# A larger row and two plain products in place of one magnitude, at one of sixteen steps of a pair sweep

**Profile.** One profiled execution on the slowest core, in us unless ns is written; L12 is line 12 of the kernel. 1 busy time (PEld: TensorE's weight loads), 2 busy tenths in 40 slices (PEclk: granted clock), 3 DMA queues, 4 the chain that ended last, 5 costly groups with the idle time before them and its releaser, 6 DMA issues.

```text
span 2651.2 us, 51733 instructions
## 1 busy us (share of the span) xinstructions
PE 2087.9 (79%) x15816; PEld 950.3 (36%) x15816; DVE 2424.0 (91%) x3856; ACT 2246.6 (85%) x2581; POOL 1509.6 (57%) x1194
## 2 busy tenths in 40 slices
PE   3777777687777777777777777779899998989577
PEld 2666665322222222222222222134444444444466
DVE  5999999699999999999999999979998998988566
ACT  2777776599999999999999999968888888887366
POOL 4566665799999999999999999601010111111000
PEclk8999999799999999999999999989999999999589
DMA  3010010344444444444444444499989998987301
GB/s 102 21 31 30 30 30 13 130 176 181 185 179 177 178 186 177 179 176 187 176 181 175 187 176 182 183 344 326 333 326 323 325 333 311 335 323 267 133 24 40
DMA packets 156320, 488.28 MB, mean 184 GB/s; under 512 B 18528, under 2 KB 44192, under 8 KB 155872
## 3 DMA queue, kind: packets, MB, share of 16 engines
q1 hardware_dynamic: 148976, 474.02, 47.7%
q0 software_dynamic: 4688, 12.83, 1.3%
q10 hardware_dynamic: 2592, 0.66, 0.1%
HBM read 252.32 MB, written 235.13 MB: 184 GB/s over the span
## 4 chain that ended last, share of the span: by engine, by line
ACT 35%; issue 22%; PE 17%; DVE 14%; DMA 8%; POOL 2%; ACTq 1%; DVEq 1%
ACT YG L741 13%; ACT ARENA L730 12%; PE PSUM L1063 6%; PE PSUM L1006 5%; DMA STATS<-skew 4%; DMA skew<-HT 4%; DVE ARENA L1228 3%; ACT YG L730 3%; ACT ARENA L753 2%; DVE YG L1287 2%; PE PSUM L1128 1%; DVE SM L1379 1%; DVE mx L1242 1%; ACT YG L769 1%; PE PSUM L1141 1%
## 5 line engine op out<-in xcount | busy, mean ns | idle before, releaser
L583 POOL TENSOR_TENSOR ARENA<-HT 128x2048 f32<-128x2048 f32 x256 | 921.5, 3628 | 52.8 <-PE PSUM L1022 52.3
L1022 PE MATMUL PSUM<-ARENA,W1T 128*64 128x512 f32 x3072 | 724.9, 602 | 212.8 <-ACT YG L741 205.0
L730 ACT ACTIVATE ARENA<-ARENA 128x2048 f32<-128x2048 f32 x384 | 886.2, 2577 | 6.4 <-POOL ARENA L583 6.4
L1379 DVE BATCH_NORM_STATS2 SM<-PSUM 128x6 f32<-128x512 f32 x1024 | 645.5, 686 | 15.5 <-PE PSUM L1022 11.1
L741 ACT ACTIVATE YG<-PSUM 128x1024 f32<-128x1024 f32 x320 | 539.8, 1687 | 1.9 <-DMA kept<-YG 1.8
L1022 PEld LDWEIGHTS PSUM<-ARENA,W1T 128*64 128x64 f32 x3072 | 190.7, 136 | 741.1 <-issue 628.7
L1366 DVE TENSOR_TENSOR ARENA<-HT,PSUM 128x2048 f32<-128x2048 f32 x128 | 291.1, 2274 | 0.0
L1022 PE MATMUL PSUM<-YG,W1T 128*64 128x512 f32 x1024 | 245.7, 600 | 53.7 <-ACT YG L741 53.7
L730 ACT ACTIVATE YG<-YG 128x2048 f32<-128x2048 f32 x128 | 281.2, 2586 | 0.0
L605 POOL DMA_DIRECT2D skew<-HT x32 | 17.8, 557 | 427.8 <-ACT HT L801 427.8
L583 POOL TENSOR_TENSOR YG<-HT 128x2048 f32<-128x2048 f32 x64 | 231.8, 3621 | 0.0
(11 more groups left out here) (257 smaller groups left out, 4023.6 us busy)
## 6 DMA issues: line engine op xcount, KB each, us to landing
kept<-YG SPq DMA_DIRECT2D x416, 512.0 KB, 2.6
MN<-kept SPq DMA_DIRECT2D x224, 512.0 KB, 5.7
ARENA<-kept SPq DMA_DIRECT2D x192, 512.0 KB, 6.0
ARENA<-in_adj_dram SPq DMA_DIRECT2D x32, 256.0 KB, 2.7
STATS<-skew POOLq DMA_DIRECT2D x32, 256.0 KB, 6.5
resid<-YG SPq DMA_DIRECT2D x32, 128.0 KB, 1.7
masks<-MN SPq DMA_DIRECT2D x1, 4096.0 KB, 11.2
H<-masks SPq DMA_DIRECT2D x32, 128.0 KB, 4.7
```

The source lines that it names most:

```text
L583: pool.tensor_tensor(pairs(PD[k % RING]), ahead(b, k), here(b, k), ALU.subtract).then_inc(diff_pool, 1)
L730: act.activation(PD[k % RING], PD[k % RING], ACT.Abs).then_inc(abs_a, 1)
L1022: ins = pe.matmul(lane(phase, k)[half * MID:(half + 1) * MID, c * 512:(c + 1) * 512], W1T[:, :], split[:, 2 * c:2 * c + 2, half, :], start ...
L1379: ins = dve.bn_stats(BNS[:, k * 12 + i * 6:k * 12 + i * 6 + 6], lane(phase, k)[:, i * 512:(i + 1) * 512])
```

**Starting point.**

| what | value |
|---|---|
| median of 3 runs | 2660.92 us (2652.39 to 2660.92) |
| the profiled execution | 2652.99 us, span 2651.2 us |
| busy over the whole span | PE 79%, DVE 91%, ACT 85%, POOL 57% |
| the first pair sweep | about 480 to 1690 us of the span, 32 graphs |
| from one graph to the next, in the sweep | 37.9 us |
| granted TensorE clock there | 1.00 |
| TensorE idle for a copy of ScalarE (L741), 800 to 1500 us | 151.5 us in 185 waits |

**Computes.**

```python
D = jnp.abs(x[:, :, None, :] - x[:, None, :, :])        # x: (32, 256, 128)
h = jnp.einsum('bijc,oc->bijo', D, W1) + b1             # W1: (64, 128)
m = jnp.mean(h, axis=(0, 1, 2))
v = jnp.mean((h - m) ** 2, axis=(0, 1, 2))
h = (h - m) / jnp.sqrt(v + EPS) * g1 + be1              # needs m and v of all graphs
```

**Modification.** At step 13 VectorE writes max(a, b) of the two rows where it wrote a - b, and ScalarE does nothing to it. TensorE uses |a - b| = 2 max(a, b) - a - b: eight products with -W1 on the rows themselves, taken from a per-graph copy of x at a fixed place (`HS`, loaded by a DMA once a graph), and four with 2 W1 on the maximum, all accumulated in the same area. The copies on VectorE go from steps 1, 6 and 11 to steps 1 and 9, and ScalarE makes eleven.

```diff
-COPY_ON_DVE = (1, 6, 11)
+COPY_ON_DVE = (1, 9)
+MAX_AT = 13
+ABS_AT = tuple(k for k in range(STEPS) if k != MAX_AT)
...
+        HS = HT[:, :, :].rearrange("p s n -> p (s n)")[:, 0:WRAP]
+        def ahead_half(k, c, half):
+            return bass.AP(HT, k + 1 + (4 * c + half) * SPAN, [[2 * N, P], [2 * SPAN, 2], [P - 1, T], [1, HALF]])
+        def here_half(k, c, half):
+            return bass.AP(HT, k + (4 * c + half) * SPAN, [[2 * N, P], [2 * SPAN, 2], [P, T], [0, HALF]])
...
+            def static_rows(b):
+                wait(sp, pair_a, known(sp, b * (2 * STEPS) - 2 * (STEPS - 1 - MAX_AT)))
+                sp.dma_start(HS, HT3[:, bass.ds(known(sp, b * WRAP), WRAP)]).then_inc(hs_in, 16)
...
-                    act.activation(PD[k % RING], PD[k % RING], ACT.Abs).then_inc(abs_a, 1)
+                    if k != MAX_AT:
+                        act.activation(PD[k % RING], PD[k % RING], ACT.Abs).then_inc(abs_a, 1)
...
+                    if k == MAX_AT:
+                        pe.wait_ge(hs_in, (b + 2) * 16)
+                        for moving in (ahead_half, here_half):
+                            for c in range(2):
+                                for half in range(2):
+                                    pe.matmul(lane(phase, k)[half * MID:(half + 1) * MID, c * 512:(c + 1) * 512], W1X[:, 1, :],
+                                              moving(k, c, half), start=moving is ahead_half, stop=False)
+                        pe.wait_ge(diff_dve, b * len(DVE_AT) + DVE_AT.index(k) + 1)
+                        for c in range(2):
+                            for half in range(2):
+                                ins = pe.matmul(lane(phase, k)[half * MID:(half + 1) * MID, c * 512:(c + 1) * 512], W1X[:, 0, :],
+                                                split[:, 2 * c:2 * c + 2, half, :], start=False, stop=True)
+                            ins.then_inc(pair_a, 1)
+                        continue
...
+            dve.tensor_scalar(W1X[:, 0, :], W1T[:, :], 2.0, None, ALU.mult)
+            dve.tensor_scalar(W1X[:, 1, :], W1T[:, :], -1.0, None, ALU.mult).then_inc(prep_v, 1)
...
                         dve.tensor_tensor(pairs(PD[k % RING]), ahead(b, k), here_in_psum(k),
-                                          ALU.subtract).then_inc(diff_dve, 1)
+                                          ALU.max if k == MAX_AT else ALU.subtract).then_inc(diff_dve, 1)
```

More of the change, by code:

```diff
@@ L240, in build @@
         W1T = sb("W1T", [P, MID])
+        W1X = H[:, 1, 0, :].rearrange("p (a o) -> p a o", a=2)
         PC = sb("PC", [P, 16])
@@ L274, in build @@
         x_loaded = [sem(f"x_loaded{i}") for i in range(X_LOADS)]
+        hs_in = x_loaded[0]
         par_loaded = sem("par_loaded")
@@ L446, in keep @@
                                  OUTGOING[STORE_SLOT[m]]).then_inc(stored_a[STORE_SLOT[m]], 16)
-            with sp.Fori(0, B) as b:
+            def static_rows(b):
+                wait(sp, pair_a, known(sp, b * (2 * STEPS) - 2 * (STEPS - 1 - MAX_AT)))
+                sp.dma_start(HS, HT3[:, bass.ds(known(sp, b * WRAP), WRAP)]).then_inc(hs_in, 16)
+            sp.wait_ge(ht3, 1)
+            sp.wait_ge(z0, B)
+            static_rows(0)
+            keep(0)
+            with sp.Fori(1, B) as b:
+                static_rows(b)
                 keep(b)
@@ L727, in first_pass @@
                         act.wait_ge(diff_pool, b * len(POOL_AT) + POOL_AT.index(k) + 1)
-                    else:
+                    elif k != MAX_AT:
                         act.wait_ge(diff_dve, b * len(DVE_AT) + DVE_AT.index(k) + 1)
-                    act.activation(PD[k % RING], PD[k % RING], ACT.Abs).then_inc(abs_a, 1)
+                    if k != MAX_AT:
+                        act.activation(PD[k % RING], PD[k % RING], ACT.Abs).then_inc(abs_a, 1)
                     if k >= COPY_LAG:
@@ L1017, in first_pass @@
                             pe.wait_ge(stats_a, before * STEPS + q + 1)
-                    pe.wait_ge(abs_a, b * STEPS + k + 1)
                     split = halves(PD[k % RING])
+                    if k == MAX_AT:
[12 more added lines that the diff above has]
+                        continue
+                    pe.wait_ge(abs_a, b * len(ABS_AT) + ABS_AT.index(k) + 1)
                     for c in range(2):
@@ L1024, in first_pass @@
                         ins.then_inc(pair_a, 1)
+            pe.wait_ge(prep_v, 2)
             triples(pe, first_pass)
@@ L1352, in _ @@
             dve.wait_ge(ht3, B)
+            dve.wait_ge(t0, B)
+            dve.tensor_scalar(W1X[:, 0, :], W1T[:, :], 2.0, None, ALU.mult)
+            dve.tensor_scalar(W1X[:, 1, :], W1T[:, :], -1.0, None, ALU.mult).then_inc(prep_v, 1)
             def first_pass(b, phase):
@@ L1401, in _ @@
             save_batch_stats(B - 1)
-            dve.wait_ge(abs_a, B * STEPS)
+            dve.wait_ge(abs_a, B * len(ABS_AT))
             dve.wait_ge(agg_saved, B)
```

**Outcome.** Run time went up by 2.2%.

The changed kernel takes 2717.05 us (median of 4 runs, 2711.79 to 2722.64) against 2660.92 for the kernel before: a ratio of 1.0217, 95% interval 1.0187 to 1.0248. It is slower, by 56 us in these medians. The profiled execution has a span of 2714.3 us, 63.1 more than before.

A forecast was written before the change was run, and what follows sets the result against it. The prediction took ScalarE to bound the first sweep before, and a loop of waits through ScalarE, VectorE and TensorE after. It added 1.25 us a graph, 40 us, to about 2657 for 2697 us, range 2640 to 2730.

The forecast's parts named there:

- the loop it was drawn from: One graph followed through ScalarE, VectorE and TensorE, step 6's copy to the next step 2: 1.3 to 1.9 us more than 37.9.
- The work by itself: ScalarE's work falls from 37.8 to 36.9 us a graph; by work alone 32 graphs would gain 29 us.
- The prediction's rival: Three areas absorb the long step, ScalarE stays full at 36.9 us a graph, about 2630 us; chance of faster 0.17.
- The move of the copies: Step 6's copy now on ScalarE: product 9 ends 0.9 us later, its second statistics start at about 1021.3 rather than 1020.41.
- the last term: First sweep's loss taken as 1.25 us a graph, 40 us, because the tighter links may slack a little.

**Why the prediction was right, and where its size fell short.**

The kernel became slower, by 56 us in medians of 2660.92 and 2717.05 us. The prediction said 2697 us, with a range of 2640 to 2730, and slower as the likeliest outcome. The direction held, and so did the loop it was drawn from; the size was short by 20 us.

**The main cause** is TensorE's step 13. Twelve products take 5.38 us where four take 1.94, and the step stands in a chain that leaves no room: it cannot start before ScalarE has copied step 10 out of the same PSUM area (the copy ends at 1013.43 us, the step starts at 1013.56), and VectorE cannot take step 13's statistics, and so not start the next graph's differences, before it has ended. With only the eight products on the rows left out, the changed kernel took 2666.97 us, 50 less. With only eight more products added to the kernel before, at the same step, it took 2752.45 us, 95 more than the 2657.23 beside it. (In that kernel TensorE's granted clock also fell in every graph from the third on, which is the likely source of about 20 of the 95; even its one graph at full clock behind the first took 40.21 us against 37.91.) The load of the rows is no rival: it is issued at 1027.58 us, lands 2.1 us later, and its rows are first used at 1053.40.

**The work by itself.** The prediction put ScalarE's work at 36.9 us a graph after the change, from magnitudes of 1.80 us and copies of 0.90. This held: without the row products, and with VectorE's second copy at step 6 instead of 9, ScalarE was full and a graph took 37.01 us, the kernel 2630.65 against 2657.23 for the kernel before. That is the gain that the change was worth on the busiest engine, 27 us. The prediction's rival was just this, about 2630 us, if the three PSUM areas absorbed the long step; they did not.

**The free time of TensorE.** In the kernel before it was idle for 21% of the sweep, some 8 us a graph, and the change added 3.4 us. The prediction did not count on this free time, rightly: it lies in pieces of some 0.8 us (151.5 us in 185 waits, in 700 us of the sweep), each of them a wait for a copy of ScalarE.

**The move of the copies.** The prediction followed step 9: its products end later, because the copy of step 6 is now on ScalarE, and the trace has VectorE wait 1.16 us for them; then come VectorE's copy of step 9, the maximum and the statistics of step 10, and ScalarE is idle until they are done. The trace has this wait, 1.14 us in each graph. As to its price: without the row products VectorE's second copy at 9 instead of 6 made 36 us, 1.3 us a graph; with them, 6 us. The two causes overlap: with the copy early VectorE gains time, and then waits for step 13, 1.87 us instead of 0.92. And the clock hides a part: the changed kernel with the copy at 6 takes 39.08 or 39.39 us in a graph at a granted clock of 1.00, 0.4 to 0.75 less than with the copy at 9, but up to 40.28 in the graphs in which the clock falls. The changed kernel with VectorE's copies back at steps 1, 6 and 11 took 2708.75 us. In the kernel before, the copies moved as in the change and nothing else took 2687.69 us, 32 more than the 2655.60 beside it; there ScalarE was full with sixteen magnitudes and eleven copies.

Three steps lead from 37.91 us a graph to 39.82: less work on ScalarE, -0.90 (37.01 measured); the copy at step 9, +1.26 (38.27); the eight products, +1.55 (39.82). In another order the last two share differently (37.01, then 39.68 with the products, then 39.82), and it is the products that come to the larger part either way, also at full clock (39.08 to 39.39 in place of 39.68).

**The step that missed** is the last term: the loop as followed gave 1.3 to 1.9 us more a graph, and the prediction then took 1.25, "as the tighter links may slack a little", for which it named no measurement. The trace has 1.91. As a whole the loop did not slacken. From the second statistics of step 9 to the end of the next graph's difference of step 2 the forecast had 16.9 us (1021.3 to 1038.2); the trace has 16.52 (1007.07 to 1023.59). The rest of the loop was longer than taken: from the start of ScalarE's magnitude of step 2 to the second statistics of the next step 9 it takes 23.29 us (1023.62 to 1046.91), where the kernel before has 21.96 (1036.37 to 1058.33) and the forecast added 0.9. The forecast let ScalarE go on without a wait from the magnitude of that step 2; in the trace it waits there only 0.25 us, and once more, 1.01 us, for the difference of step 5. VectorE, late from step 13, has next to no idle time (0.14 us) to catch up in between.

**What it did not have** is the clock. In the sweep of the kernel before, the granted clock read 1.00 from 600 us on. In the changed kernel TensorE has one idle stretch of 1.97 us a graph, and in every third graph the step after it takes 3.0 to 3.3 us instead of 1.94:

```profile
1034.92 1.94 PE L1060 MATMUL PSUM<-ARENA,W1T 128*64 128x512 f32 x8 [1.97 <-ACT YG L765]
...
1074.75 3.13 PE L1060 MATMUL PSUM<-ARENA,W1T 128*64 128x512 f32 x8 [1.97 <-ACT YG L765]
```

This cost nothing there: from the fourth graph on, those with and without it take 39.83 or 39.84 us. The delay is taken up in a later wait: in the graph shown with it VectorE waits 0.46 us for step 9 instead of 1.16. The Trainium skill, in "TensorE: Matmul & The Clock Gate", section "A second HAM failure mode: psum-queue depth-cycling", tells of a kernel whose array swings between half and full rate because TensorE often idles briefly between groups as it cycles through PSUM. The trace agrees on the swing, with a granted clock of 0.50 for the 2 us from 1076 us of the changed kernel, which is 1.2 of 2.4 GHz; but frequent short waits did not bring it by themselves, as the kernel before, with 185 of them in 700 us, stayed at 1.00.

The Trainium skill, in "Perfetto Trace Analysis", section "Identifying the Most-Contended Engine", has the engine of the highest occupancy optimized first. ScalarE was that engine before, and taking work off it was worth 27 us here as long as nothing else grew. In the changed kernel it is still the busiest, at 188.06 of 200 us, and is not what sets the pace: with one copy less on ScalarE (2708.75 against 2710.79 us, VectorE's other copies at 1 and 6 in both) next to nothing was won. The trace and that rule part there. The same page's section "Optimization Strategy" has one look for the gaps between an engine's instructions and what ended them, and this agrees: ScalarE's three waits of 1.14, 0.25 and 1.01 us name VectorE each time, and VectorE's longest waits name TensorE's step 9 (1.16 us) and step 13 (0.92 us).

**What to carry to other kernels.**

Idle time of an engine is free only in the place where it lies: before more work goes to an engine with time to spare (here TensorE, 79% busy), follow one turn of the buffers through all engines, add up the links with the new durations, and compare that sum with the work of the busiest engine. Where each of a few shared buffers is filled, read and copied in a fixed order, one long step cannot be made up by shorter ones that each wait for their own buffer. Do not discount such a sum without a measurement that shows the slack: here it came out at 1.3 to 1.9 us a graph, was taken as 1.25, and the trace had 1.91. And when two causes lie in one loop, run both alone and both together, since removing either shows only what the other leaves over.

**What the runs showed of the hardware.**

TensorE's granted clock falls at times in the changed kernel's sweep, which keeps TensorE 84% busy. In the kernel before with the longer step alone, each wait of 1.97 us was followed by a fall, in every graph from the third on: in the one shown the granted clock read 0.56 in the 2 us after it, and a step of four products took 3.28 us instead of 1.94. In the kernel before, with more idle time in total but in pieces of at most 0.9 us, the granted clock read 1.00 in every 100 us from 600 us to the sweep's end. With the whole change and VectorE's copy at step 6, the same wait of 1.97 us is followed by a full clock in one graph (a step of four in 1.94 us, the graph 39.08 us) and a lower one in the next (3.38 us, the graph 40.28 us). Which of the two happens does not follow from the length of the wait alone; no run tells what else decides.

A step of twelve products takes the same time whether eight of them read the rows of x in place (5.38 us in the changed kernel) or all twelve read the buffer of differences (5.37 us from first start to last end in the kernel before with the longer step).

The records of ScalarE are 2.7 us long for a magnitude where it is never idle, and 1.9 us in the changed kernel, at the same 1.80 us from start to start. So the length of such a record is not the price of the instruction; the pace is in the starts.
